# Products of probabilities and values: four head pairs of a query tile behind one another

### Which function is being tuned?

```python
def _attention_message(Q, K, V, senders, receivers, n_nodes):
    scale = 1.0 / sqrt(Q.shape[-1])
    scores = jnp.einsum('ehd,ehd->eh', Q[receivers], K[senders]) * scale
    smax = jax.ops.segment_max(scores, receivers, num_segments=n_nodes)
    ex = jnp.exp(scores - smax[receivers])
    denom = jax.ops.segment_sum(ex, receivers, num_segments=n_nodes)
    att = ex / denom[receivers]
    out = jax.ops.segment_sum(att[:, :, None] * V[senders], receivers, num_segments=n_nodes)
    return (out, att)
...
out = msg.reshape(n_nodes, HEADS * DV) @ W_ff.T + b_ff
...
x = x + _L1_gnn_ref(h, edge_index, L1_gnn_W_qkv, L1_gnn_b_qkv, L1_gnn_W_ff, L1_gnn_b_ff)
```

### What does the change do?

For the first four query tiles, all four head pairs' products are placed where the last pair's stood; the last tile keeps its places. A block of transposed probabilities now lives longer, so the ring has 60 blocks: 40 where they were, and 20 in a second tensor in the place of `qk_f`, the staging of queries and keys, and the two fills' waits follow the ring's size. The first use of the second tensor waits until `qk_f` is no longer read.

```diff
--- before.py
+++ after.py
@@ -69,6 +69,7 @@
     BG = 32
     BROWS = 2 * BG + R + T
     NS, NPR = 3, 6
+    PSLOTS = 60
     assert (N, D, E, R, T) == (625, 512, 10000, 3, 3) and EC * EL == E
 
     with ExitStack() as ctx:
@@ -180,7 +181,8 @@
         qk_f = place("qk_f", o_ss, [P, 2, NP], F32)
         s_sb = place("s_sb", o_r4, [P, NS, NP], F32)
         p_sb = place("p_sb", o_r4 + 7680, [P, NPR, NP], F32)
-        pT = place("pT", o_z1, [P, NT * H, P], F32)
+        pT_one = place("pT_one", o_z1, [P, NT * H, P], F32)
+        pT_two = place("pT_two", o_ss, [P, PSLOTS - NT * H, P], F32)
         msg_f = place("msg_f", o_r4 + 23040, [P, KD, P], F32)
         r_sb = place("r_sb", o_r4 + 25088, [P, KD, P], F32)
         msgT = place("msgT", o_r4 + 27136, [P, 2, 2, KD, P], F32R)
@@ -325,7 +327,8 @@
         for f, at in enumerate(turn_at):
             placed += [(at, "turn", f), (at + 0.1, "fill", f)]
         pv_at = [turn_at[((2 * n + 2) * NT - 1) // 4] + PV for n in range(NT * KD)]
-        placed += [(pv_at[n // 2 * 2 + 1], "pv", n) for n in range(NT * KD)]
+        pv_with = [n // KD * KD + KD - 1 if n < (NT - 1) * KD else n // 2 * 2 + 1 for n in range(NT * KD)]
+        placed += [(pv_at[pv_with[n]], "pv", n) for n in range(NT * KD)]
         for it in range(NT):
             msg_at = max(pv_at[(it + 1) * KD - 1], it * H + RB) + 0.1
             placed += [((it + 1) * H, "norm", it), (it * H + RB, "rb", it)]
@@ -348,6 +351,11 @@
         def pv_place(it, a):
 
             return banks[:, 4, a * P:(a + 1) * P] if it < NT - 1 else banks[:, a, 0:P]
+
+        def turned(n, count=4):
+
+            s = n % PSLOTS
+            return pT_one[:, s:s + count, :] if s < NT * H else pT_two[:, s - NT * H:s - NT * H + count, :]
 
         def split_count(n):
 
@@ -680,9 +688,11 @@
                                          accum_out=denom[:, it, h:h + 1]).then_inc(s_exp, 1)
                 elif kind == "fill" and n % 2 == 0:
                     act.wait_ge(s_tr, n + 1)
-                    if 4 * n + 3 >= NT * H:
-                        act.wait_ge(s_pv, (4 * n + 3 - NT * H) // (2 * NT) + 1)
-                    nc.scalar.activation(pT[:, 4 * n % (NT * H):4 * n % (NT * H) + 4, :],
+                    if 4 * n + 3 >= PSLOTS:
+                        act.wait_ge(s_pv, (4 * n + 3 - PSLOTS) // (2 * NT) + 1)
+                    elif 4 * n + 3 >= NT * H:
+                        act.wait_ge(s_qk, split_count(2 * KD))
+                    nc.scalar.activation(turned(4 * n),
                                          banks[:, 5 + n % 2, :].rearrange("p (s i) -> p s i", s=4), ACT.Copy
                                          ).then_inc(s_pta, 1)
                 elif kind == "rb":
@@ -1026,9 +1036,9 @@
                         split_q(KD - 1)
                 elif kind == "fill" and n % 2 == 1:
                     dve.wait_ge(s_tr, n + 1)
-                    if 4 * n + 3 >= NT * H:
-                        dve.wait_ge(s_pv, (4 * n + 3 - NT * H) // (2 * NT) + 1)
-                    nc.vector.tensor_copy(pT[:, 4 * n % (NT * H):4 * n % (NT * H) + 4, :],
+                    if 4 * n + 3 >= PSLOTS:
+                        dve.wait_ge(s_pv, (4 * n + 3 - PSLOTS) // (2 * NT) + 1)
+                    nc.vector.tensor_copy(turned(4 * n),
                                           banks[:, 5 + n % 2, :].rearrange("p (s i) -> p s i", s=4)
                                           ).then_inc(s_ptd, 1)
                 elif kind == "norm":
@@ -1347,10 +1357,10 @@
                         pe.wait_ge(s_msg, KD * it)
                     for jt in range(NT):
                         for hh in range(2):
-                            s = ((2 * n + hh) * NT + jt) % (NT * H)
+                            s = (2 * n + hh) * NT + jt
                             h = 2 * a + hh
                             ins = mm(pv_place(it, a)[64 * hh:64 * hh + 64],
-                                     v_sb[:, jt, h * DK:(h + 1) * DK], pT[:, s, :],
+                                     v_sb[:, jt, h * DK:(h + 1) * DK], turned(s, 1)[:, 0, :],
                                      start=(jt == 0), stop=(jt == NT - 1), skip_group_check=True)
                     ins.then_inc(s_pv, 1)
                 elif kind == "rb":
```

### What did one profiled run look like?

The page is one execution under the profiler, slowest core; times in us unless marked ns, Lnnn a source line. Parts: engine busy times, 40 slices in busy tenths (PEclk is TensorE's granted clock), DMA queues, the critical chain, the costliest instruction groups (busy, mean ns, idle before and its releaser), DMA issues.

```text
span 314.1 us, 5396 instructions
## 1 busy us (share of the span) xinstructions
PE 290.3 (92%) x1966; PEld 226.7 (72%) x1966; DVE 199.0 (63%) x481; ACT 143.6 (46%) x282; POOL 66.8 (21%) x98
## 2 busy tenths in 40 slices
PE   2848799999999999999899999999799999999995
PEld 1512254554677788678787889999689998999984
DVE  6899977997143344334356952884887858676742
ACT  1151344442425422424334441677867666665731
POOL 7042004210383234630001510320000102020202
PEclk9999999999999999999999999999999999999999
DMA  5765980110162400032600000000000000000001
GB/s 184 262 239 200 374 329 34 44 60 34 39 206 97 136 3 3 2 134 57 213 0 0 2 0 3 0 0 3 0 2 0 37 2 0 37 0 35 3 33 32
DMA packets 10970, 22.29 MB, mean 71 GB/s; under 512 B 950, under 2 KB 966, under 8 KB 10938
## 3 DMA queue, kind: packets, MB, share of 16 engines
q1 hardware_dynamic: 8772, 16.80, 15.5%
q0 software_dynamic: 800, 2.62, 2.2%
q10 hardware_dynamic: 1366, 2.45, 2.1%
HBM read 15.60 MB, written 6.26 MB: 70 GB/s over the span
## 4 chain that ended last, share of the span: by engine, by line
PE 79%; DVE 12%; ACT 3%; DMA 2%; issue 2%; DVEq 0%
PE banks L1264 14%; PE banks L1209 9%; PE banks L1250 9%; PE banks L1154 8%; PE banks L1352 7%; PE banks L1336 7%; PE banks L1107 6%; PE banks L1325 6%; PE banks L1374 4%; DVE key_hot L838 3%; DVE row_hot L845 2%; DMA raw<-in_L_gnn_W_qkv_dram 2%; PE banks L1239 1%; PE banks L1196 1%; PE banks L1364 1%
## 5 line engine op out<-in xcount | busy, mean ns | idle before, releaser
L1107 PE MATMUL banks<-key_hot,row_hot 128*128 128x480 f16 x120 | 33.2, 427 | 8.8 <-DVE key_hot L838 8.7
L1021 DVE CUSTOM_DVE_ANT_0 s_sb<-banks,mask_add 128x640 f32<-128x640 f32 x40 | 32.4, 821 | 12.8 <-PE banks L1325 12.6
L678 ACT ACTIVATE p_sb<-s_sb,neg_max 128x640 f32<-128x640 f32 x40 | 32.9, 825 | 12.4 <-DVE neg_max L1021 12.1
L838 DVE TENSOR_SCALAR key_hot<-iota,picked 128x480 f16<-128x480 f16 x120 | 37.0, 375 | 0.0
L1209 PE MATMUL banks<-adjT,h 128*128 128x320 f16 x240 | 33.1, 299 | 0.4 <-DVE zT_even L897 0.4
L1107 PEld LDWEIGHTS banks<-key_hot,row_hot 128*128 128x128 f16 x120 | 12.8, 107 | 26.7 <-DVE key_hot L838 9.6
L1209 PEld LDWEIGHTS banks<-adjT,h 128*128 128x128 f16 x240 | 23.3, 98 | 9.8 <-DVE zT_even L897 0.7
L1336 PE MATMUL banks<-ident,p_sb 128*128 128x128 f32 x200 | 29.8, 275 | 0.4 <-ACT pT L685 0.2
L1264 PE MATMUL banks<-w_hl,zT_even 128*128 128x512 f32 x120 | 29.3, 394 | 0.0
L1325 PE MATMUL banks<-k_hi,q_st 128*128 128x320 f32 x80 | 26.5, 340 | 2.0 <-DVE neg_max L1021 2.0
L1250 PE MATMUL banks<-h2T,wqkvT 128*128 128x320 f32 (+1 forms) x192 | 28.1, 308 | 0.0
(11 more groups left out here) (179 smaller groups left out, 468.6 us busy)
## 6 DMA issues: line engine op xcount, KB each, us to landing
w_self<-in_L_gnn_W_self_dram SPq DMA_DIRECT2D x3, 1024.0 KB, 9.3
raw<-in_L_gnn_W_rel_dram SPq DMA_DIRECT2D x3, 1024.0 KB, 15.6
raw<-in_L_gnn_W_qkv_dram SPq DMA_DIRECT2D x3, 1024.0 KB, 5.4
sorted_rows<-zero_rows ACTq DMA_DIRECT2D x1, 1792.0 KB, 10.5
self_rows<-hs SPq DMA_DIRECT2D x7, 256.0 KB, 2.0
hs<-sorted_rows SPq DMA_DIRECT2D x1, 1280.0 KB, 7.1
xs<-in_x_dram SPq DMA_DIRECT2D x1, 1024.0 KB
raw<-in_L_gnn_W_ff_dram SPq DMA_DIRECT2D x1, 1024.0 KB
```

The source lines that it names most:

```text
L678: nc.scalar.activation(p_sb[:, n % NPR, :], s_sb[:, n % NS, :], ACT.Exp, scale=-1.0, bias=neg_max[:, it, h:h + 1], accum_out=denom[:, it, ...
L838: return nc.vector.tensor_scalar(to_key, iota[:], float(KEYS * w), key, ALU.add, ALU.is_equal)
L1021: nc.vector.tensor_tensor_reduce(s_sb[:, n % NS, :].rearrange("p (a j) -> p a j", a=2), banks[:, c:c + 2, 0:HALF], mask_add[:, it, :].rear ...
L1107: mm(banks[:, w % 2, 0:KEYS], row_hot[:, w % 2, k, :], key_hot[:, w % 2, k, :], start=(k == 0), stop=True, skip_group_check=True).then_inc ...
```

### How long did it take before?

| what | value |
| --- | --- |
| time, median of 3 runs | 315.65 us (315.42 to 315.82) |
| span of the profiled execution | 314.1 us |
| TensorE matmul busy | 290.3 us, 92% |
| VectorE busy | 199.0 us, 63% |
| ScalarE busy | 143.6 us, 46% |
| score products (L1325) | 26.5 + 23.6 us |
| transposes of probabilities (L1336) | 29.8 us |
| products with the values (L1352) | 24.0 us |
| score pass on VectorE (L1021) | 32.4 us |

### What happened to the run time?

Run time went up by 0.52%.

The changed kernel took 317.36 us (316.91 to 317.76, 4 runs) and the kernel before, on the same chip, 315.74 us (315.42 to 315.84); ratio 1.0052, 95% interval 1.0034 to 1.0070. It is slower by 1.6 us. The profiled execution has a span of 315.6 us, 1.5 more than before.

What follows compares the result with a forecast made beforehand. The prediction took TensorE to set the end of the attention stage, busy all of 8.00 us from 238 to 246 us. It summed 315.65 - 0.5 + 0.9 + 0.45 = 316.5 us, range 315.0 to 317.8.

Steps and rivals of the forecast that it cites:

- each vanished stretch gives back 0.13 us: Attention stage, first four query tiles: each separate stretch of products removed from TensorE saves about 0.13 us, 0.5 for four.
- the two parts that it counted: Around a stretch on TensorE: it starts 0.10 us late, and the four transposes behind it need about 0.06 us more.
- wait 1.2 us for the score pass: Tile 0, first vanished stretch: after one set of transposes TensorE waits 1.2 us for VectorE's pass that frees the bank.
- later slack in the tile: Tile 0: later slack gives back perhaps 0.3 us of the 1.2 us wait, so about 0.9 us is lost.
- 1.15 and 1.25 us for TensorE and VectorE: Later tiles, without a stretch: scores and transposes take TensorE about 1.15 us a head, near VectorE's 1.25.
- 0.15 us of waits in each of three later tiles: Tiles after tile 0: TensorE waits 0.15 us in each of three, 0.45 us in all.
- Why the later tiles were nearly safe: Later tiles: the output projection's products stand beside the normalisation, and VectorE idled 2.45 us behind such a stretch.
- The sum it made: Whole kernel: 0.5 us gained from handovers, 0.9 lost in tile 0 and 0.45 in later tiles, giving 316.5 us.
- no wait on the longer ring: Wider ring of transposed probabilities: it holds the fills that now come before their products are read, with no wait seen.

### Why was the prediction right, and where its terms were off?

The main cause of the measured outcome: in the first query tile (tile 0), VectorE's normalisation of the row sums (four steps, 1.5 us, after 0.4 us of waiting for the last exponential) stands in its queue ahead of the score pass that frees TensorE's score bank. The first stretch of products with the values used to keep TensorE busy for 2.4 us just then. With that stretch moved behind the next four heads, TensorE had only one set of transposes to issue and then stood still: the next score product came 1.64 us behind them, not 0.41. The test, each time against the kernel before measured beside it: without these steps the changed kernel took 315.05 us and the kernel before 315.38, where with them the changed one is 1.6 us slower (317.36 and 315.74); with tile 0 alone back in two stretches the changed kernel took 315.12, the kernel before 315.47.

The prediction was 316.5 us, range 315.0 to 317.8; measured 317.36. It named this wait and its place. That its sum came as close as 0.9 us is in part luck, since two errors in its terms had opposite signs. The terms, one by one:

- It said that each vanished stretch gives back 0.13 us, 0.5 for four. The trace gives 0.25 each (a separate stretch occupied 2.43 us with its handovers, the second half of a long one 2.18), 1.0 for four. Too small: the two parts that it counted, 0.10 us ahead of a stretch and 0.06 in the transposes behind it, make 0.16 and not 0.13, and it left out that the 40 products themselves take 2.33 us up to the next transposes, 0.15 more than in a longer stretch. (The transposes behind a vanished stretch take 0.05 us less; that is counted with the losses below.)
- It said that TensorE would issue its transposes and then wait 1.2 us for the score pass behind the normalisation. The time from the transposes to the score product grew from 0.41 to 1.64 us, 1.23. Right in place and size.
- It said that later slack in the tile would give back 0.3 of it, leaving 0.9 us lost in tile 0. This is the step that was mis-sized: the tile lost 1.91 us before its stretch. Nothing came back, and there was nothing to take it from: in the kernel before, TensorE shows no idle time behind another engine in this tile after 230.69 us. And two more losses came, 0.24 and 0.33 us, where TensorE's transposes waited for ScalarE's fills of the bank that they write (ended at 235.96 and 237.74, transposes at 236.10 and 237.89); a tenth went in small pieces. The lag had passed from VectorE to ScalarE: VectorE waited for TensorE again from 236.06 on, while ScalarE, whose exponentials had waited for the late score passes, worked without a pause from 234.56 to 239.84. By the times between starts, four heads without other work take TensorE 4.50 us (three of 1.02 and one with two sets of transposes, 1.44), 1.13 a head; ScalarE takes 1.12 (0.82 for an exponential and 0.48 for a fill, of which it has five in eight heads) and VectorE 1.13 (0.75 for a pass, 0.60 for a fill, as many). In this tile ScalarE has the copy of the broadcast (`r_sb`, 0.48) on top. That is why it could not catch up; this reason is argued, the waits are seen. The prediction had 1.15 and 1.25 us for TensorE and VectorE, the latter from durations that overlap, no such figure for ScalarE, and it used them for the later tiles only.
- It allowed 0.15 us of waits in each of three later tiles. From the first projection product of tile 0 to that of the last tile the changed kernel gained 0.12 us, 0.04 a tile where 0.25 was given back, so each lost 0.21. It is seen in the eight transposes ahead of each long stretch, from whose start to the next score product it takes 1.06, 1.07 and 1.06 us (254.81 to 255.87, 272.40 to 273.47, 290.01 to 291.07), not 0.80, 0.80 and 0.79: 0.26 or 0.27 each, less the 0.05 of the transposes behind a vanished stretch. In tile 1 the second four of the eight start at 255.49, behind a fill of ScalarE that ends at 255.34. Why the later tiles were nearly safe was right: there six of the projection's products stand beside the normalisation (in tile 1, 1.64 us from 248.40, the steps from 248.09 to the score pass of 249.36), and the next score product, at 250.23, follows its transposes after the usual 0.36.
- The sum it made, 0.85 us, has come out at 1.5 to 1.6: -1.0 + 1.91 + 0.63 = 1.54, against 1.55 between the two traces (from the first score pass to the last tile's first projection product) and 1.62 between the medians. Two errors of opposite sign were in it: 0.5 us too little gain, and 1.2 us too little loss with the later tiles' waits.
- It saw no wait on the longer ring. The ring of 60 slots cost nothing that can be seen: with it and with tile 0's products in two stretches the ratio is 0.9993 (0.9983 to 1.0003).

The Trainium skill, "PSUM — Partial Sum Buffer", section "Engine vs sequencer instructions", says that the queues of ScalarE and VectorE are strictly first in, first out. The trace agrees: the score pass that TensorE waited for began at 232.35, right after the normalisation's last step of 231.75, though its score products had been issued from 229.13 to 229.65. The Trainium skill, "Perfetto Trace Analysis", section "Optimization Strategy", says that interleaving regimes of a kernel in which different engines are the most contended may improve its performance. That is what the two separate stretches did and what the change undid: products that need only TensorE stood between heads that load VectorE and ScalarE as much as TensorE. In tile 0 the measured price of taking them out was 1.67 us.

What stays open: that ScalarE's fills are what held the transposes, in tile 0 (0.24 and 0.33 us) and in the later tiles, is read from the order of the traces; no run made ScalarE's part lighter.

### What carries over to other kernels?

Work that needs only the bottleneck engine is also cover: before gathering it, look at what the other engines do under each piece of it, above all at steps that stand in their queues ahead of the one that frees a buffer. Gathering saves only the handovers (0.25 us each here); what it uncovers can cost more (1.91 us), and most in the first tile, where the later stages that give cover elsewhere have not begun. And time that the bottleneck engine has lost comes back only where it would have waited later anyway: look for such waits before counting on slack. Follow the lag through every engine between, too: here it reached TensorE once from VectorE (1.23 us) and twice more through ScalarE (0.57 us), after VectorE had caught up.

### What was not expected of the hardware?

- The idle time before an instruction in the trace is less than what was lost: TensorE's bracket said 1.03 us where the start-to-start time had grown by 1.23, and two losses of 0.24 and 0.33 us had no bracket, since the modelled end of the matmuls ahead covers them. Times between starts of the same neighbours in both traces added up to the measured difference; the waits did not (1.0 of 1.9 us).
- A second half of products that follows the first without a break took 2.18 us for 40 matmuls, while a separate stretch of 40 took 2.33 from its start to the next transposes and 2.43 with the handover ahead of it.
